# A fused cross-attention and feed-forward layer: the prologue reordered, and the first batch's Q and K pieces moved

## The diff under test

- TensorE begins with twelve 128-column matmuls on a constant tile, whose results nobody reads.
- VectorE makes the four low parts of K before it copies the transposed x. Stack 0 of K is then issued in eight DMAs of the whole length, no longer in sixteen of half the length.
- Stack 0 of Q is issued by two engines: rows 0 and 1 by the sync engine, rows 2 and 3 by ScalarE.
- The means of |w2| come before the first two pieces of V, in another PSUM slot, and ScalarE takes |w2| before Q's high parts.
- In the first iteration, K piece 0 of batch 1 moves to step 35 (bank 0), Q piece 1 goes to bank 1, and K pieces 1 and 2 move to behind step 45 and behind `values(22)`.

```diff
             sp.wait_ge(k_lo, 4)
-            stack_k(0, slice(S, T))        # before it: k_lo 2, stack_k(0, slice(0, S))
+            stack_k(0)
             sp.wait_ge(q_lo, 2)
-            stack_q(0)
-            sp.wait_ge(tx_ready, 2)
+            stack_q(0, range(2))
             load_x(1, xn, x_loaded)
             stack(1)
...
# TensorE, the iteration
-                if not first:
+                if first:
+                    pe.wait_ge(ctx_loaded, 16 * n + 16)
+                    project_k(0, bank[0])
+                else:
                     for c in range(CT):
                         project_o(1, c, bank[0])
                 for e in range(35, 38):
                     scores(n, e)
...
-                if not last:
+                if first:
+                    pe.wait_ge(q_lo, 2 * n + 3)
+                    project_q(1, bank[1])
+                elif not last:
                     pe.wait_ge(exp_done, SLOTS * n + 43)
                     project_q(1, half_slot(0, 0))
...
-                if not last:
+                if not first and not last:
                     pe.wait_ge(k_lo, 4 * n + 5)
                     project_k(1, bank[1])
...
                     scores(n, 44)
                     scores(n, 45)
-                if not last:
+                if first:
+                    pe.wait_ge(q_lo, 2 * n + 4)
+                    project_k(1, bank[1])
+                elif not last:
                     pe.wait_ge(k_lo, 4 * n + 6)
                     project_k(2, bank[1])
...
                 for j in range(20, 23):
                     values(n, j)
+                if first:
+                    pe.wait_ge(k_lo, 4 * n + 6)
+                    project_k(2, bank[1])
...
# TensorE, the prologue
+            pe.wait_ge(mean_w_set, 1)
+            for m in range(12):
+                nc.tensor.matmul(bank[0][:, 0:P], mean_w[:], mean_w[:], start=True, stop=True)
             pe.wait_ge(wk_loaded, 16)
...
+            pe.wait_ge(abs_ready, 1)
+            pe.wait_ge(k_lo, 4)
+            for half in range(2):
+                mean_w2(half, half_slot(1, half))
             pe.wait_ge(wv_loaded, 32)
             project_v(0, bank[1])
             project_v(1, bank[0])
-            pe.wait_ge(mean_w_set, 1)
-            pe.wait_ge(abs_ready, 1)
-            pe.wait_ge(k_lo, 4)
-            for half in range(2):
-                mean_w2(half, half_slot(0, half))
             pe.wait_ge(alpha_taken, 2)
...
# ScalarE
-                    exps(n, 4, 41)
+                    exps(n, 4, 35)
+                    stacks_built(n)
+                    k_high(n + 1, 0, bank[0])
+                    exps(n, 35, 41)
...
-            q_high(0, 0, half_slot(2, 0))
-            q_high(0, 1, half_slot(2, 1))
             act.wait_ge(w2_loaded, 16)
             for half, to in enumerate((y, xn2)):
                 last = nc.scalar.activation(to[:].rearrange("p m c -> p (m c)"), w2t_raw[:, half, :], ACT.Abs)
             last.then_inc(abs_ready, 1)
+            q_high(0, 0, half_slot(2, 0))
+            q_high(0, 1, half_slot(2, 1))
+            act.wait_ge(q_lo, 2)
+            for r in range(2, 4):
+                for odd in range(2):
+                    act.dma_start(q_stack[ROWS * odd + DH * r:ROWS * odd + DH * (r + 1), 0:2, :].bitcast(F32),
+                                  q_split[DH * odd:DH * (odd + 1), 1, :, :]).then_inc(stack_ready[0], 16)
...
# VectorE, the prologue
-            for c in range(CT):
-                take_x(0, c, bank[c], wait_q=False)
             dve.wait_ge(const_loaded, 48)
             for k in range(4):
                 k_low(0, k, half_slot(k // 2, k % 2))
+            for c in range(CT):
+                take_x(0, c, bank[c], wait_q=False)
```

More of the change, by code:

```diff
@@ L98, in stacked @@
         def stacked(g, b):
-            per = STACK_0 if g == 0 else STACK
-            return per * b + per
+            return STACK_0 * b + STACK if g == 0 else STACK * b + STACK
         def up_bank(m):
@@ L149, in store, with stack_q @@
                 sp.dma_start(out[b].rearrange("(m p) c -> p m c", p=P), xn2[:]).then_inc(xn2_free, 16)
-            def stack_q(g):
-                for r in range(4):
+            def stack_q(g, rows=range(4)):
+                for r in rows:
                     for odd in range(2):
@@ L183, in _ @@
                 sp.dma_start(to[:].rearrange("p c n -> p (c n)"), w1[:, m * T:(m + 1) * T]).then_inc(w1_loaded, 16)
-            sp.wait_ge(k_lo, 2)
-            stack_k(0, slice(0, S))
             sp.wait_ge(k_lo, 4)
-            stack_k(0, slice(S, T))
+            stack_k(0)
             sp.wait_ge(q_lo, 2)
-            stack_q(0)
-            sp.wait_ge(tx_ready, 2)
+            stack_q(0, range(2))
             load_x(1, xn, x_loaded)
@@ L466, in iteration @@
                 values(n, 15)
-                if not first:
+                if first:
+                    pe.wait_ge(k_lo, 4 * n + 5)
+                else:
                     pe.wait_ge(o_taken, 2 * p + 2)
@@ L724, in iteration @@
                 if not last:
-                    stacks_built(n)
+                    if not first:
+                        stacks_built(n)
                     q_high(n + 1, 0, bank[1])
@@ L729, in iteration @@
                     split_y(p)
-                if not last:
+                if first:
+                    q_high(n + 1, 1, bank[1])
+                elif not last:
                     q_high(n + 1, 1, half_slot(0, 0))
@@ L743, in iteration @@
                 exps(n, 44, 46)
-                if not last:
+                if first:
+                    k_high(n + 1, 1, bank[1])
+                    exps(n, 46, 48)
                     k_high(n + 1, 2, bank[1])
-                exps(n, 46, 64)
+                    exps(n, 48, 64)
+                else:
+                    if not last:
+                        k_high(n + 1, 2, bank[1])
+                    exps(n, 46, 64)
             act.wait_ge(const_loaded, 48)
@@ L987, in _ @@
                 k_low(0, k, half_slot(k // 2, k % 2))
+            for c in range(CT):
+                take_x(0, c, bank[c], wait_q=False)
             for t in range(CT):
                 q_low(0, t, half_slot(2, t))
-            dve.wait_ge(wv_loaded, 32)
-            take_v(0, 0, bank[1])
-            take_v(0, 1, bank[0])
             dve.wait_ge(w1_loaded, 32)
@@ L999, in _ @@
             done(nc.vector.tensor_scalar(alpha1[:], alpha1[:], 1.0 / D, None, ALU.mult))
+            for half in range(2):
+                take_alpha2(half, half_slot(1, half))
+            dve.wait_ge(wv_loaded, 32)
+            take_v(0, 0, bank[1])
+            take_v(0, 1, bank[0])
             dve.wait_ge(w2_loaded, 16)
@@ L1003, in _ @@
             nc.vector.memset(dve_idle, 0.0).then_inc(w2_used, 1)
-            for half in range(2):
-                take_alpha2(half, half_slot(0, half))
             def iteration(n, p, first, last, norm_next_x):
@@ L1040, in iteration @@
                     check_attention(p, 1)
-                if not first:
+                if first:
+                    k_low(n + 1, 0, bank[0])
+                else:
                     take_o(p, 1, bank[0])
@@ L1052, in iteration @@
                     split_y(p)
-                if not last:
+                if first:
+                    q_low(n + 1, 1, bank[1])
+                elif not last:
                     q_low(n + 1, 1, half_slot(0, 0))
```

## The program it belongs to

```python
x = x + attention(layernorm(x), ctx, mask, Wq, bq, Wk, bk, Wv, bv, Wo, bo)
x = x + ffn(layernorm(x), w1, b1, w2, b2)
# attention: softmax(q k^T / sqrt(16) + mask) v, 16 heads, then Wo and bo
# ffn: bw = mean(|w|, axis=1) * sign(w);  out = gelu(x bw1^T + b1) bw2^T + b2
# x (8, 512, 256), ctx (8, 1024, 256), mask all zeros, hidden 1024, all float32
```

## Where the time went without the edit

| what | value |
|---|---|
| time, median of 3 (lowest to highest) | 818.04 us (816.97 to 819.77) |
| the profiled execution: its own time, its span | 820.38 us, 818.5 us |
| mean granted TensorE clock | 0.974 of full speed |
| TensorE matmul busy | 748.1 us (91% of the span) |
| ScalarE busy | 595.5 us (73%) |
| VectorE busy | 472.8 us (58%) |
| DMA queue, share of 16 engines | 51.5% |

### One profiled run, no edit

How to read it: one execution, slowest core, us unless ns; L and a number is a source line. 1 busy time by engine, 2 the same in 40 slices (tenths; PEclk the granted TensorE clock), 3 DMA queues, 4 the chain that set the end, 5 groups by cost and what they waited for, 6 DMA issues and landing times.

```text
span 818.5 us, 13490 instructions
## 1 busy us (share of the span) xinstructions
PE 748.1 (91%) x4578; PEld 375.5 (46%) x4578; DVE 472.8 (58%) x952; ACT 595.5 (73%) x667; POOL 16.5 (2%) x21
## 2 busy tenths in 40 slices
PE   6598899999999999999999999999999999888664
PEld 3433344364444734365434734455444734355244
DVE  4441376367844677357754677266763585256855
ACT  2288688967888678976888688976888678886521
POOL 0000000000000000000000000000000000000000
PEclk9799999999999999999999999999999999999868
DMA  6786389434880379423980378514790359503100
GB/s 228 140 201 148 52 175 185 105 52 123 178 163 28 58 179 190 109 42 118 180 173 26 51 172 189 126 29 125 159 163 37 51 148 179 87 0 103 52 0 29
DMA packets 42702, 93.15 MB, mean 114 GB/s; under 512 B 11056, under 2 KB 23856, under 8 KB 39472
## 3 DMA queue, kind: packets, MB, share of 16 engines
q1 hardware_dynamic: 42672, 92.78, 51.5%
HBM read 38.21 MB, written 4.19 MB: 52 GB/s over the span
## 4 chain that ended last, share of the span: by engine, by line
issue 95%; PE 2%; DVE 1%; POOL 0%; POOLq 0%; ACT 0%; DVEq 0%
PE slot L367 1%; PE slot L378 1%; POOL rstd L276 0%; PE slot L323 0%; DVE xn L816 0%; DVE xn L954 0%; DVE xn L965 0%; POOLq L278 0%; DVE hf L912 0%; DVE hf L918 0%; DVE h_parts L948 0%; DVE x_parts L939 0%; PE bank L614 0%; ACT x_parts L708 0%; DVE h_parts L946 0%
## 5 line engine op out<-in xcount | busy, mean ns | idle before, releaser
L703 ACT ACTIVATE probs<-slot 128x1024 f32<-128x1024 f32 x512 | 487.7, 1026 | 95.0 <-PE slot L343 73.9
L354 PE MATMUL bank<-probs,v_aug 128*32 128x512 f32 x2048 | 242.1, 602 | 0.0
L343 PE MATMUL slot<-q_stack,k_stack 64*128 64x512 f32 x1024 | 191.4, 456 | 28.9 <-ACT probs L703 19.2
L343 PEld LDWEIGHTS slot<-q_stack,k_stack 64*128 64x128 f32 x1024 | 84.3, 186 | 178.2 <-ACT probs L703 127.4
L354 PEld LDWEIGHTS bank<-probs,v_aug 128*32 128x32 f32 x2048 | 56.8, 110 | 125.6 <-issue 101.8
L714 ACT ACTIVATE hf<-slot,b_s,alpha 128x512 f32<-128x512 f32 x64 | 49.1, 777 | 45.7 <-DVE h_parts L948 38.2
L367 PE MATMUL slot<-x_parts,w_sign 128*128 128x512 f32 x256 | 73.9, 423 | 3.0 <-DVE x_parts L939 3.0
L378 PEld LDWEIGHTS slot<-w_sign,h_parts 128*128 128x128 f32 x512 | 66.8, 188 | 6.8 <-DVE h_parts L948 3.1
L378 PE MATMUL slot<-w_sign,h_parts 128*128 128x256 f32 x512 | 69.4, 283 | 0.4 <-DVE h_parts L948 0.4
L308 PE MATMUL bank<-wv,ctx_s 128*128 128x256 f32 x256 | 67.4, 403 | 0.0
L301 PE MATMUL bank<-ctx_s,wk 128*128 128x512 f32 x112 | 53.6, 600 | 9.8 <-DVE k_split L842 9.8
(11 more groups left out here) (98 smaller groups left out, 529.8 us busy)
## 6 DMA issues: line engine op xcount, KB each, us to landing
k_stack<-k_split SPq DMA_DIRECT2D x192, 128.0 KB, 4.5
q_stack<-q_split SPq DMA_DIRECT2D x256, 64.0 KB, 2.6
k_stack<-k_split SPq DMA_DIRECT2D x128, 64.0 KB, 2.3
stage<-in_mask SPq DMA_DIRECT2D x16, 512.0 KB, 4.0
xnT<-in_mask SPq DMA_DIRECT2D x16, 512.0 KB, 5.6
ctx_s<-in_ctx_t SPq DMA_DIRECT2D x7, 1024.0 KB, 4.8
xn<-in_x SPq DMA_DIRECT2D x8, 512.0 KB, 3.6
y<-in_x SPq DMA_DIRECT2D x8, 512.0 KB, 4.7
```

Of the source, the lines that this page charges most:

```text
L343: last = nc.tensor.matmul(slot[e % 3][:, a * S:(a + 1) * S], k_stack[ROWS * a:ROWS * (a + 1), p, kc * P:(kc + 1) * P], q_stack[ROWS * a:RO ...
L354: last = nc.tensor.matmul(bank[g % 2][32 * h:32 * h + 32, :], v_aug[:, kc, g % 2, (g // 2) * GH + h, :], probs[:, e % 8, (h % 2) * S:(h % ...
L703: nc.scalar.activation(probs[:, e % 8, :], slot[e % 3][:], ACT.Exp, scale=SCALE).then_inc(exp_done, 1)
```

## Measured

Change in run time: -0.83%.

| what | before | after |
|---|---|---|
| median of 4 executions | 818.90 us | 812.50 us (810.40 to 813.09) |
| ratio after / before, 95% interval | | 0.9917 [0.9893, 0.9942] |
| the profiled execution: its own time, its span | 820.38, 818.5 us | 810.40, 808.6 us |
| mean granted TensorE clock of that execution | 0.974 | 0.979 |

The change makes the kernel 6.4 us faster. 805 us was forecast, with a range up to 811: the direction holds, the size does not.

What follows compares the result with a forecast made beforehand. TensorE's own list, busy for 91% of the span, was taken to set the end; 9.3, 2 and 2.5 us sum to 13.8 us off, giving 804.2, rounded up to 805 us, range 799 to 811.

Steps and rivals of the forecast that it cites:

- First scores 9.3 us earlier (at 27 us): Prologue: shorter issue of K and Q stack 0 lets the first scores start near 27 us instead of 36.3.
- Q's data 5.5 us behind the start of its issue: Q's stack 0 with two issuers: issue from 21.5 to 24 us, landing at 26.5, scores near 27.
- Matmuls on a constant, about 2 us: K's projection, 10.17 us for sixteen passes: constant matmuls bring most early half-speed passes to full speed, about 2 us.
- 2 us from the clock between 30 and 50 us: Without the idle time before the first scores, the clock should not drop to 0.62 and 0.87 there: 2 us.
- 2.5 us from the pieces in the thin places: First iteration, window 90 to 100 us with 7.53 us of matmuls: spreading out the K pieces takes back 2.5 us.
- The way to the other side: K piece 0 at step 35 waits some 11 us for batch 1's context: about 821 us; slower was given 0.02.
- the margin for small new waits: Whole kernel: the summed forecast of 804.2 us was rounded up to 805 for small new waits.

Runs made afterwards that it cites:

- the two kernels whose Q projection ran at full speed: The changed kernel with nine and eight more constant matmuls in two idle places of TensorE, 809.97 us; the changed kernel without its twelve constant matmuls, 811.83 us.

## Looking back

### Why the prediction was wrong

The main cause of the measured outcome: the new prologue is the whole gain that can be seen, and the new first iteration brings none. With the new prologue and the old first iteration the kernel took 812.66 us, 6.55 us under the 819.21 us of before on the same chip; the whole change took 812.79 us there; the new first iteration alone took 818.25 us, a ratio of 0.9997 [0.9980, 1.0014]. The intervals reach 1.4 to 3.1 us to either side, so an effect of about 1 us of the new iteration could hide in them; the 2.5 us that were forecast for it did not show.

The prediction added three terms, 9.3, 2 and 2.5 us, to 13.8 us. All three were too large: the first in two of its sizes, the other two in their mechanism.

- **First scores 9.3 us earlier (at 27 us).** They start at 29.50 us, 6.8 us earlier than the 36.29 of before; at the first exponential it is 5.1 to 7.05 us, by which traces are compared. Right in kind: K's chain of issues shrank as forecast, from 10.31 to 5.26 us, K's part starts at 14.73 us (15 was forecast), and Q's issue then starts at 22.95 us and not at 29.46. That makes 6.5 of the 6.8 us. Two sizes failed, this one and the next. Q's low parts were put at 21.5 us and came 1.45 us later. The transposed x, copied behind K's low parts, left TensorE idle for 1.98 us, and half of the Q projection then ran at half speed: 5.37 us for passes that took 3.67 before, granted clock 0.66. With that idle place filled by more constant matmuls the issue started at 21.37 us.
- **Q's data 5.5 us behind the start of its issue, inside the same 9.3.** It was put so low because a second issuer was to halve the 5.01 us of issuing. It took 6.55 us to the first scores, and 6.83 before: the two issuers needed 3.27 and 3.56 us, and each DMA landed 3.4 us behind its issue where 2.3 us had been enough. In the two kernels whose Q projection ran at full speed the issuers needed 2.40 to 2.74 us, but the whole way was 6.5 and 7.6 us. So the second issuer shortened the issuing and hardly the landing. The DMAs landed slowest (4.5 us, with two idle places of TensorE filled) where the share of the DMA engines was highest (0.91 while Q was issued, 1.04 behind it); no run separates that from other causes, and none leaves out the second issuer alone. The Trainium skill, page "DMA: Bandwidth & Descriptors", section "Issuing engines are not separate DMA queues", says that issuing from several engines saves only the time on the issuing sequencer, since all run on the same 16 engines. The trace agrees: 1.45 us less of issuing (3.56 against 5.01), and 0.28 us less on the whole way.
- **Matmuls on a constant, about 2 us, counted inside the 9.3.** K's projection did become shorter, 7.03 us against 10.17 and 9.12 in two traces of the old prologue. But the kernel without these matmuls took 811.83 us, a ratio of 0.9915 against 0.9917 with them: the gain was handed back in the Q projection and in V piece 2, slowed with them (5.37 and 3.17 us) and at full speed without (3.67 and 1.99 us).
- **2 us from the clock between 30 and 50 us.** The step that failed: with the long wait gone, the clock was expected not to fall there any more. That wait shrank from 8.18 to 1.93 us, and the clock still falls there. The first nine steps take 8.63 us in the two kernels whose Q projection runs at full speed; in these the clock does not fall behind the first scores either. They take 9.86 to 10.24 us with the new prologue, and 11.10 or 10.83 with the old one. The gain is 0.6 to 1.2 us. The length of the pause does not decide it: one of the two kernels without the fall waits 1.87 us at the same place. From step 0 to step 35 the trace with the new prologue and the old iteration is 2.46 us shorter than that of before (38.88 against 41.34), which looks like the forecast, but 1.6 us of it come from a fall of the clock near 61 us in that one trace of before. Another trace with the old prologue does not have it. That agreement is luck.
- **2.5 us from the pieces in the thin places.** The places were there, and from step 35 to step 48 the change wins 3.3 us (20.30 against 23.57). The step that failed is taking that as a gain of the whole. K piece 0 was moved to step 35, where TensorE waits for the context of batch 1: 1.94 us in one trace of the changed kernel, 3.08 in another with the granted clock at 0.66 behind it, and 2.70 with the new iteration alone. From step 32 to step 35 these traces need 5.02, 6.99 and 5.78 us, against 2.87 before and 2.86 with the new prologue alone. That is 2.2, 4.1 and 2.9 us longer, which is the gain given back. At full clock the stretch grows by the wait and about 0.2 us more, an estimate from three traces, so it is the wait that costs and not the piece. With the context issued ahead of stack 3 that wait was gone, and ScalarE waited 1.34 us for stack 3 in its stead, since the piece overwrites what the stacks are copied from; from step 32 to 35 it still took 4.79 us.
- **The way to the other side.** The prediction named this wait, and put it at 11 us if the DMA list moved no earlier. The list did move, by 7.6 us (63.19 against 70.75), so the wait was 2 to 3 us. It was priced only as a rare case and not as a part of the likeliest one; the margin for small new waits was 0.8 us.
- **The sum.** In the prediction's own terms the runs show 5.1 to 7.05 us for the start, 0.6 to 1.2 for the clock behind it, and none for the K pieces: 5.7 to 8.3 us, where the medians give 6.4 and 6.55. The first two traces alone lie 9.9 us apart, because that of before holds the 1.6 us near 61 us and the later of the two starts. A forecast from one trace takes such accidents for costs that a change can remove.

### What to carry to other kernels

Before work is moved to an earlier empty place, look up when every one of its inputs lands, and also when what it overwrites has been read: here both stood at the end of one DMA list, and moving one of them up only made the other the last. Price a chain of DMAs from the first issue to the last landing and not by its issue times: here a second issuer took 1.45 us off the issuing and 0.28 us off the way to the scores. A warm-up was worth nothing here, since the next idle time cost what it had won: test the kernel without it before keeping it. And before a slow stretch in one trace is counted as a gain to come, see whether a second execution has it.

### What the runs showed of the hardware

An idle time of the same 1.98 us before the Q projection went with a fall of the clock in the changed kernel (granted clock 0.66 from 15 to 20 us, 5.37 us for eight passes, the lower of the two levels, 1.2 GHz, for half of them) and with none in the kernel without the constant matmuls (granted clock 1.00, 3.67 us). In these traces the length of a pause alone does not tell whether the clock falls; the work ahead of it differs, transposes behind a K projection that ended near 13 us or near 16. The clock also falls in one execution and not in another of the same instructions: sixteen passes near 60 us took 3.19 us in one trace (granted clock 0.84 from 60 to 70 us) and 1.92 us in the other (1.00). The granted clock in the windows view is also not the whole story: in the kernel before it reads 1.00 from 0 to 10 us, while K's projection needed 10.17 us for sixteen passes that took 7.03 us after the constant matmuls. Copies of 64 KB into Q's stack landed 2.3 us behind their issue with one issuer, and 3.4 to 4.5 us behind it with two.
